# Folding the gate and output weights of a recurrent decoder into its context

**Profiler page.** How to read it: one execution, slowest core, us unless ns; L and a number is a source line. 1 busy time by engine, 2 the same in 40 slices (tenths; PEclk the granted TensorE clock), 3 DMA queues, 4 the chain that set the end, 5 groups by cost and what they waited for, 6 DMA issues and landing times.

```text
span 1490.8 us, 36942 instructions
## 1 busy us (share of the span) xinstructions
PE 1221.2 (82%) x14073; PEld 831.7 (56%) x14073; DVE 635.6 (43%) x2239; ACT 362.5 (24%) x1255; POOL 227.6 (15%) x424
## 2 busy tenths in 40 slices
PE   2899999999999999988789999996067768988881
PEld 1588888888888888833344444442033333455550
DVE  3544444444444444444612222222658866431223
ACT  2122222222222222201022222221057730013330
POOL 0000000000000000000411111112733301012214
PEclk9755555555555555559989999998579989999995
DMA  8000000000000000012179999995600030029986
GB/s 209 5 0 0 0 0 0 0 0 0 0 0 0 0 0 0 0 42 79 69 273 353 356 340 369 346 355 203 184 3 0 0 141 22 36 93 318 307 295 191
DMA packets 64255, 171.04 MB, mean 115 GB/s; under 512 B 8293, under 2 KB 24485, under 8 KB 57574
## 3 DMA queue, kind: packets, MB, share of 16 engines
q1 hardware_dynamic: 54150, 137.70, 25.8%
q0 software_dynamic: 10080, 33.04, 7.8%
HBM read 143.94 MB, written 26.77 MB: 115 GB/s over the span
## 4 chain that ended last, share of the span: by engine, by line
PE 62%; DVE 12%; DMA 11%; issue 4%; ACT 4%; POOL 3%; SPq 3%; DVEq 0%; POOLq 0%; ACTq 0%
PE bank L1185 10%; PE bank L1058 8%; DMA region<-in_w 7%; PE bank L1199 5%; PE bank L1083 4%; PE bank L1125 4%; PE bank L1038 4%; PE bank L1064 4%; PE bank L1075 3%; PE bank L1036 3%; PE bank L1142 3%; POOL hidT L818 3%; PE bank L1052 2%; PE bank L1067 2%; PE bank L1061 2%
## 5 line engine op out<-in xcount | busy, mean ns | idle before, releaser
L1185 PE MATMUL bank<-region,xgT 128*128 128x512 f32 (+1 forms) x624 | 233.7, 518 | 21.6 <-DMA region<-in_w 21.0
L1185 PEld LDWEIGHTS bank<-region,xgT 128*128 128x128 f32 x624 | 113.5, 192 | 102.0 <-issue 83.1
L1036 PE MATMUL bank<-al,region 128*128 128x16 f16 x2080 | 124.9, 175 | 17.2 <-DVE al L506 17.2
L671 DVE SCALAR_TENSOR_TENSOR ga<-gth,bank 128x256 f32<-128x256 f32 (+1 forms) x78 | 28.7, 368 | 257.9 <-ACT gth L931 257.9
L1058 PE MATMUL bank<-va,th 128*16 128x2 f32 x4096 | 119.5, 166 | 21.0 <-ACT th L888 21.0
L1058 PEld LDWEIGHTS bank<-va,th 128*16 128x16 f32 x4096 | 114.0, 103 | 38.0 <-ACT th L888 38.0
L811 POOL DMA_INDIRECT xg<-hid_d,tli x78 | 74.3, 952 | 385.8 <-PE bank L1178 353.2
L1036 PEld LDWEIGHTS bank<-al,region 128*128 128x128 f16 x2080 | 108.7, 104 | 38.1 <-DVE al L506 35.7
L1199 PE MATMUL bank<-region,zT 128*128 128x512 f32 x250 | 121.9, 600 | 0.9 <-DVE zT L678 0.9
L1038 PE MATMUL bank<-al,region 128*128 128x16 f16 x2080 | 114.4, 174 | 0.0
L1038 PEld LDWEIGHTS bank<-al,region 128*128 128x128 f16 x2080 | 106.1, 104 | 0.0
(11 more groups left out here) (211 smaller groups left out, 1900.9 us busy)
## 6 DMA issues: line engine op xcount, KB each, us to landing
region<-in_w SPq DMA_DIRECT2D x47, 1024.0 KB, 6.7
region<-in_w SPq DMA_DIRECT2D x78, 512.0 KB, 8.0
y_d<-ob SPq DMA_DIRECT2D x78, 256.0 KB, 5.6
region<-in_w SPq DMA_DIRECT2D x31, 256.0 KB, 6.6
hid_d<-hid SPq DMA_DIRECT2D x16, 256.0 KB, 3.7
region<-in_s SPq DMA_DIRECT2D x3, 1024.0 KB, 4.9
xres<-in_x SPq DMA_DIRECT2D x8, 256.0 KB, 4.1
region<-comb_d SPq DMA_DIRECT2D x2, 1024.0 KB, 13.3
```

The costliest lines, as they stand in the source:

```text
L1036: ins = t.matmul(dst, toep[:, w], al2[:, 0, :], start=(u in FIRST), stop=False)
L1185: ins = t.matmul(bank[2 + b.par][:, 0:2 * I], xgT[b.par][:, c, :], wbuf1[b.slot][:, c, 0:2 * I], start=(c == 0), stop=(c == HC - 1))
```

**Timings so far.**

| | before |
|---|---|
| median of 3 runs | 1485.11 us (1483.75 to 1488.92) |
| span of the profiled execution | 1490.8 us |
| TensorE busy, whole span | 1221.2 us (82%) |
| VectorE, ScalarE busy | 635.6 us, 362.5 us |
| gate products L1083 | 512 passes, 66.2 us busy |
| location evictions L468 | 130, 62.7 us busy |

**Reference program.**

```python
def step(carry, tgt):
    s, c, alpha = carry
    f = conv1d(alpha, conv_w)                      # 10 filters, 101 taps
    e = va . tanh(enc_proj + (s @ Wa_s.T)[:, None, :] + f @ Wa_f.T + ba)
    e = where(mask, e, -1e30)
    alpha_new = softmax(e)
    g = einsum('bt,btd->bd', alpha_new, hbatch)    # context, weighted
    y = tanh(g @ L_gy_w.T + L_gy_b + s @ L_sy.T) @ L_yy_w.T + L_yy_b
    rec = tgt @ L_ys.T + s @ L_ss.T + g @ L_gs_w.T + L_gs_b
    ig, fg, cg, og = split(rec, 4)
    c_next = sig(fg) * c + sig(ig) * tanh(cg)
    s_next = sig(og) * tanh(c_next)
    return (s_next, c_next, alpha_new), y

x = x + tanh(g_xattn[0]) * decoder(ctx_1024, layernorm(x), ...)
x = x + tanh(g_ffn[0])   * mixture_of_16_experts_top_4(layernorm(x))
x = x + tanh(g_xattn[1]) * attention(layernorm(x), ctx_1024, mask)
x = x + tanh(g_ffn[1])   * mixture_of_16_experts_top_2(layernorm(x))
```

**Patch.** Ahead of the loop the context is multiplied by the gate and output weights (`cwh`, 128 x 2 x 8 x 320, two 16-bit parts, scaled by its largest absolute value), so the context products of the loop give the gates without `gT` and the products on it. The gates stand on 128 partitions, two side by side, with the target part and the state part added in the same bank. The state is split into two 16-bit parts on two halves of the partitions (`sst`), its weights into three (`ws3`). The attention is placed by two products with a scaled pattern (`dn`) in place of the transposition. The location products form three groups, and the third runs behind the state product; two of their evictions move between the additions of the state term. Behind the loop the output term comes from the attention history (`ahist`) and `cwh`. The diff, cut to its core:

```diff
-GROUPS = [(0, 10), (10, 32)]
-
-CHUNKS = [(0, 5), (5, 10), (10, 18), (18, 25), (25, 32)]
+GROUPS = [(0, 10), (10, 24), (24, 32)]
+
+CHUNKS = [(0, 5), (5, 10), (10, 17), (17, 24), (24, 32)]
...
+        SW, EB, AT, SE = bank[1][:, 0:B], bank[3], bank[4], bank[6][0:B, 0:1]
+        GT = bank[5][:, 0:2 * 3 * B].rearrange("p (q s b) -> p q s b", q=2, s=3)
...
+            for j in range(8):
+                v.wait_ge(s["cw_used"], j + 1)
+                ins = v.tensor_reduce(cabs[:, j:j + 1], ctxw[:, j, :], AX.X, ALU.max, apply_absolute_value=True)
+            link(ins)
+            v.tensor_reduce(cscale[:, :], cabs[:, :], AX.X, ALU.max).then_inc(s["cmax_in"], 1)
+            v.wait_ge(s["cmax_mm"], 1)
+            link(v.tensor_reduce(crow[:, :], bank[1][0:1, 0:P], AX.X, ALU.max))
+            v.tensor_scalar(crow[:, :], crow[:, :], 1e-3, None, ALU.max).then_inc(s["cmax_in"], 1)
+            v.wait_ge(s["cmax_mm"], 2)
+            link(v.tensor_copy(cmax[:, :], bank[1][:, 0:1]))
+            link(v.reciprocal(cscale[:, :], cmax[:, :]))
+            v.tensor_scalar(tscale[:, :], cmax[:, :], 0.5 / (WTOP * PSCALE), None, ALU.mult)
+            v.tensor_scalar(yscale[:, :], cmax[:, :], 1.0 / (WTOP * PSCALE), None, ALU.mult)
+            v.tensor_scalar(gscale[:, :], cscale[:, :].broadcast_to([P, 2]), WTOP * PSCALE, None, ALU.mult)
+            link(v.tensor_scalar(ctxw[:, :, :], ctxw[:, :, :], cscale[:, 0:1], WTOP, ALU.mult, ALU.mult))
+            v.tensor_scalar(gscale[0:HS, 1:2], gscale[0:HS, 1:2], 2.0, None, ALU.mult).then_inc(s["cw_rdy"], 1)
...
+            v.tensor_scalar(ws[:, 0:P], ws[:, 0:P], 0.5 / PSCALE, None, ALU.mult)
+            v.tensor_scalar(lsyT[UP, :], lsyT[UP, :], gscale[UP, 0:1], 0.5 / PSCALE, ALU.mult, ALU.mult)
+            for n, g in enumerate((P, P + 2 * HS)):
+                v.tensor_scalar(ws[:, g:g + 2 * HS], ws[:, g:g + 2 * HS], gscale[:, 0:1], 0.5 / PSCALE, ALU.mult, ALU.mult)
             link(v.memset(nmax[:, :], 0.0))
+            link(v.tensor_scalar(ws[:, P + 2 * HS:P + 3 * HS], ws[:, P + 2 * HS:P + 3 * HS], 2.0, None, ALU.mult))
+            link(v.tensor_copy(ws3[:, 0, :], ws[:, :]))
+            link(v.tensor_tensor(wsr[:, :], ws[:, :], ws3[:, 0, :], ALU.subtract))
+            link(v.tensor_copy(ws3[:, 1, :], wsr[:, :]))
+            v.tensor_tensor(ws3[:, 2, :], wsr[:, :], ws3[:, 1, :], ALU.subtract)
...
+            v.wait_ge(s["cw_used"], 9)
+            v.tensor_tensor(cwh[:, 1, :, :], ctxw[:, :, :], cwh[:, 0, :, :], ALU.subtract).then_inc(s["cw_rdy"], 1)
...
-            v.wait_ge(s["loc_rdy"], 2)
-            for n in range(2):
-                link(encoder_location(n))
+            v.wait_ge(s["loc_a"], 1)
+            link(encoder_location(0))
             base = ch[0]
-            PER = 4
-            UA = GROUPS[1][0]
+            PER = 7
             with v.Fori(0, L // 2) as l2:
                 for l in (2 * l2, 2 * l2 + 1):
                     k = [0]
@@ -482,53 +499,59 @@
                         k[0] += 1
                         ins.then_inc(s["dchain"], 1)
 
-                    def clink(ins):
-                        note(ins)
-                        v.wait_ge(s["dchain"], base + l * PER + k[0])
-
-
-                    v.wait_ge(s["sw_rdy"], l + 1)
-                    for n, (u0, u1) in enumerate(CHUNKS):
-                        if u0 == UA:
-                            v.wait_ge(s["dchain"], base + l * PER)
+                    def noted(back=0):
+                        v.wait_ge(s["dchain"], base + l * PER + k[0] - back)
+
+                    def add_state(n):
+                        u0, u1 = CHUNKS[n]
                         sl = slice(u0 * B, u1 * B)
                         v.tensor_tensor(pact[:, sl].rearrange("p (u b) -> p u b", b=B),
                                         encloc[:, sl].rearrange("p (u b) -> p u b", b=B),
                                         SW.unsqueeze(1).broadcast_to([P, u1 - u0, B]), ALU.add).then_inc(s["pact_rdy"], 1)
+
+                    v.wait_ge(s["sw_rdy"], l + 1)
+                    noted()
+                    add_state(0)
+                    add_state(1)
+                    v.wait_ge(s["loc_b"], l + 1)
+                    note(encoder_location(1))
+                    noted()
+                    add_state(2)
+                    v.wait_ge(s["loc_c"], l + 1)
+                    note(encoder_location(2))
+                    add_state(3)
+                    noted()
+                    add_state(4)
                     v.wait_ge(s["eb_rdy"], l + 1)
                     v.tensor_reduce(nmax[:, :], EB[0:B, 0:T], AX.X, ALU.max, negate=True).then_inc(s["nmax_rdy"], 1)
                     v.wait_ge(s["p_rdy"], l + 1)
-                    clink(v.reciprocal(rinv[:, :], psum_e[:, :]))
-                    v.tensor_scalar(pn[0:B, :].rearrange("p (r t) -> p r t", r=2), prob[:, :].unsqueeze(1).broadcast_to([B, 2, T]),
-                                    rinv[:, 0:1], PSCALE, ALU.mult, ALU.mult).then_inc(s["r_rdy"], 1)
+                    note(v.reciprocal(rinv[:, :], SE))
+                    noted()
+                    v.tensor_scalar(dn[:, :], cn("spread", B), rinv[:, 0:1], PSCALE, ALU.mult, ALU.mult).then_inc(s["d_rdy"], 1)
 
                     v.wait_ge(s["at_rdy"], l + 1)
-                    v.tensor_copy(al2[:, 0, :], AT[:, 0:B]).then_inc(s["al_rdy"], 1)
-                    halves = [(slice(h * T, (h + 1) * T), slice(h * 8, (h + 1) * 8)) for h in range(2)]
-                    for r_, b_ in halves:
-                        v.tensor_copy(ae[r_, 0, b_], AT[r_, b_])
+                    v.wait_ge(s["ahist_rdy"], l + 1)
+                    v.tensor_copy(al2[:, 0, :], AT[:, 0:2 * B]).then_inc(s["al_rdy"], 1)
                     v.wait_ge(s["al_rdy"], 2 * l + 1)
-                    for r_, b_ in halves:
-                        ins = v.tensor_tensor(ae[r_, 1, b_], AT[r_, b_], al2[r_, 0, b_], ALU.subtract)
-                    ins.then_inc(s["ae_rdy"], 1)
-                    v.tensor_tensor(al2[:, 1, :], AT[:, 0:B], al2[:, 0, :], ALU.subtract).then_inc(s["al_rdy"], 1)
+                    v.tensor_tensor(al2[:, 1, :], AT[:, 0:2 * B], al2[:, 0, :], ALU.subtract).then_inc(s["al_rdy"], 1)
                     v.wait_ge(s["gt_rdy"], l + 1)
-                    v.wait_ge(s["ghist_rdy"], l + 1)
-                    v.tensor_reduce(gT[:, :], GT[:, 0:2 * B].rearrange("p (s b) -> p b s", s=2), AX.X,
-                                    ALU.add).then_inc(s["gT_rdy"], 1)
-                    v.wait_ge(s["loc_rdy"], 2 * l + 3)
+                    v.tensor_reduce(gsum[:, :, :], GT.rearrange("p q s b -> p q b s"), AX.X, ALU.add).then_inc(s["gs_rdy"], 1)
+                    v.wait_ge(s["loc_a"], l + 2)
                     note(encoder_location(0))
 
-                    v.wait_ge(s["tg_rdy"], 2 * l + 1)
-                    v.scalar_tensor_tensor(la[:, :], tg[:, 0, :], 1.0, tg[:, 2, :], ALU.add, ALU.mult)
-                    clink(v.scalar_tensor_tensor(lb[:, :], tg[:, 1, :], 1.0, c2[:, :], ALU.add, ALU.mult))
-                    v.scalar_tensor_tensor(c2[:, :], lb[:, :], 0.5, la[:, :], ALU.mult, ALU.add).then_inc(s["c2_rdy"], 1)
-                    v.wait_ge(s["tg_rdy"], 2 * l + 2)
+                    v.wait_ge(s["tg_rdy"], l + 1)
+                    v.scalar_tensor_tensor(la[UP, :], tg[0:HS, 0, :], 1.0, tg[0:HS, 1, :], ALU.add, ALU.mult)
+                    note(v.scalar_tensor_tensor(lb[UP, :], tg[UP, 0, :], 1.0, c2[UP, :], ALU.add, ALU.mult))
+                    noted()
+                    v.scalar_tensor_tensor(c2[UP, :], lb[UP, :], 0.5, la[UP, :], ALU.mult, ALU.add).then_inc(s["c2_rdy"], 1)
+                    note(v.tensor_scalar(og[UP, :], tg[UP, 1, :], 1.0, PSCALE, ALU.add, ALU.mult))
+                    noted()
                     v.wait_ge(s["tc_rdy"], l + 1)
                     v.wait_ge(s["shist_rdy"], l + 1)
-                    v.scalar_tensor_tensor(s2[:, :], tg[:, 3, :], 1.0, tc[:, :], ALU.add, ALU.mult).then_inc(s["s_rdy"], 1)
-                    v.wait_ge(s["loc_rdy"], 2 * l + 4)
-                    note(encoder_location(1))
+                    v.tensor_tensor(sst[UP, :], og[UP, :], tc[UP, :], ALU.mult)
+                    note(v.tensor_tensor(s2[UP, :], og[UP, :], tc[UP, :], ALU.mult))
+                    noted()
+                    v.tensor_tensor(sst[0:HS, :], s2[UP, :], sst[UP, :], ALU.subtract).then_inc(s["s_rdy"], 1)
...
+                g.wait_ge(s["al_rdy"], 2 * l + 2)
+                g.tensor_copy(ahist[:, l, :, :], al2[:, :, B:2 * B]).then_inc(s["ahist_rdy"], 1)
...
+            for j in range(8):
+                c.wait_ge(s["cw_mm"], j + 1)
+                c.copy(ctxw[:, j, :], bank[4 + j % 4][:, 0:NG]).then_inc(s["cw_used"], 1)
+            c.wait_ge(s["cw_rdy"], 2)
+            c.copy(cwh[:, 0, :, :], ctxw[:, :, :]).then_inc(s["cw_used"], 1)
...
                     c.activation(prob[:, :], EB[0:B, 0:T], ACT.Exp, bias=nmax[:, 0:1],
```

(176 more changed lines are left out.)

26 lines of the change are left out of this document (6 added, 20 removed).

**Forecast.** The prediction took latency around the loop's closed ring of TensorE, VectorE and ScalarE as the bound: -0.65 us a step, -42 us over 64 steps, plus perhaps 5 us around the loop, from 1490 us to 1448 us, range 1424 to 1472.

**Outcome.** New time over old: 0.973, so faster.

The changed kernel takes 1447.14 us, the median of four runs (1446.0 to 1448.91), against 1485.86 us for the kernel before in runs beside it: a ratio of 0.973, 95% interval 0.9712 to 0.9749. That is 38.7 us less.

The account below looks back on a forecast made before the run.

Parts of the forecast that it names:

- a loop that shrinks by 42 us: TensorE's recurrent loop, 64 steps of about 9.13 us: five stretch changes sum to -0.65 us a step, -42 us in all.
- 5 us of new work around it: Outside the loop: folding the context ahead and many small history products behind cost perhaps 5 us, partly under the loads.
- the ring: Each loop step, a closed ring through TensorE, VectorE and ScalarE: latency around it counts, not busy time; -0.65 us a step.
- The score products come later: State product to the end of the score products, 3.07 us before: about as late as before, +0.1 us a step.
- The two evictions: Location evictions of groups two and three, on VectorE between the additions: estimated at 0.45 and 0.35 us.
- the last stretch: End of the context products to the next state product, 2.59 us before: about 2.15 us, -0.45 us a step.
- The 16-bit state product: State product on TensorE: three 16-bit passes should save about 0.3 us over the 0.59 us product.
- The two terms around the context products: Attention's first copy to the context products: about -0.35 us; context products growing from 24 to 32: +0.25 us.
- The way to a slower kernel: VectorE adds about 0.8 us a step instead of 0.1, set-up 10 us: 1493 us; slower had a chance of 0.07.
- the granted clock would be 0.50 in the loop: TensorE's granted clock in the recurrent loop: still at 0.50 after the change.

**Why the predicted time was right, and which step was not.**

The forecast was 1448 us (1424 to 1472), from a loop that shrinks by 42 us and 5 us of new work around it. The time was 1447.14 us. The loop came out near its size, 37 us, while the 5 us around it had the wrong sign: 38.7 less 37 leaves about 2 us saved there. The two misses, 5 us short and 7 us over, offset each other in the total, so that the number came out within 1 us is luck; that the loop gained about what it did is not.

**The main cause: the gate products left the ring.** Each of the 64 steps is a closed chain of latencies, and in the kernel before the separate products with the gate weights held it for 0.99 us. The chain of waits of the kernel before:

```profile
339.04 0.80 PE bank L1075 x24
339.84 0.22 PE bank L1038 x8
340.17 0.99 PE bank L1083 x8
```

L1083 is those products (L1075 the context products, L1038 location products); the gates' tanh waited for them, and so did the 22 location places behind them in TensorE's queue, which the next state product followed. With the weights folded into the context, the context products deliver the gates at once: 32 products in 1.01 us where 24 took 0.80 us. With products of the size of the gate products put back into the changed kernel, their results unused and the gates' tanh made to wait for them, it took 1510.74 us, 63.6 us more, and 25 us more than the kernel before. So to be without them is worth about 64 us in the changed ring, and all else that the change does, the larger context products included, costs 25 us of that. What the parts of this rest do singly was tried for two of them, the third location group and the 16-bit state product, and not for the new way to place the attention.

**Where the rest of the 64 us went.** The prediction said that from the end of the context products to the next state product 0.45 us would be saved; it was 0.39 us by the chain (2.59 to 2.20), and 0.32 us by the starts on the timeline. This is the largest miss inside the step. Without the 0.99 us the other links of that stretch grew. The sum takes 0.26 us over 96 elements where it took 0.19 us over 32. In the kernel before the tanh of three gates ran beneath the products of the fourth, so the first cell operation followed the gate products by 0.06 us; now it starts 0.48 us after the gate sum is there, behind a tanh of 0.32 us and one location eviction of 0.38 us on VectorE. The cell operations take 0.10 us longer up to the new cell value, and two more operations on VectorE split the state, 0.30 us. In return the state product no longer waits for location products: before, it started 0.18 us after the new state was there (342.18 to 342.36), now 0.05 us after its split (337.34 to 337.39).

**The score products come later, as forecast.** Counted from the state product, they were to end 0.1 us later, because two location evictions now stand between VectorE's additions; it was 0.15 us by the chain and 0.08 us by the starts on the timeline. The two evictions, estimated at 0.45 and 0.35 us, took 0.44 and 0.34 us. What the forecast did not say is that this was avoidable: TensorE idles 1.13 us ahead of the state product, room for the eight places that were moved behind it (16 products, started 0.027 us apart). With two location groups again, and the rest as changed, the kernel took 1435.88 us. The third group cost 11 us: the forecast counted the going of the long second group among the savings of the last stretch.

**The 16-bit state product** was to save 0.3 us on TensorE, with the split of the state as a cost of the last stretch. With a 32-bit product put back for it, the kernel took 1459.84 us, so it saves 12.7 us. It takes 0.26 us in place of 0.62 us, and 0.22 us of that goes to the split.

**The two terms around the context products.** The forecast had the stretch from the attention's copy to the context products fall by 0.35 us, as four small VectorE operations go. It did: the first context product starts 0.49 us after the copy (333.70 to 334.19), where it was 0.84 us. And it had the 32 context products cost 0.25 us more; they cost 0.20 us more. Its price of 0.033 us a product is the 0.80 us of the 24 divided by their number, and so holds a share of the 0.17 us that the last one takes from start to end. The starts are 0.027 us apart in both kernels: (0.80 - 0.17) / 23 before, (1.01 - 0.17) / 31 after. The Trainium skill, "TensorE: Matmul & The Clock Gate", section "Wait — 56ns, not 53.3ns?", states that starts of matmuls come no closer than about 25 ns however few their columns; the trace agrees, with 27 ns for four columns. The chain of waits, which shows the context products only from the end of the location product ahead of them, would make these two changes -0.21 and +0.06 us.

**The step that failed: the work around the loop.** It was sized at about +5 us; by the medians it came out at about -2 us. In the profile the first softmax maximum comes at 59.0 us, 4.1 us earlier than before, and in the three kernels with one part put back at 59.9 to 60.9 us, so 2 to 4 us earlier; the end of the decoder stayed as it was (7.63 us before, 7.70 us after, for the products over the histories). The products of the context with the weights, their scaling and their split did lengthen the work of the first 40 us (VectorE 14.58 to 23.15 us, TensorE 9.77 to 15.59 us), but the loads of the weights were waited for anyway. That wait ended at 35.65 us instead of 38.48; one of the loads of before, the 512 KB of `ctxP`, is gone, and whether that is why was not tried. Two windows of each kernel, the last stretch of that wait and the start of the target products, show what else happened (start and end, length, busy us and count of TensorE, its weight loads, VectorE, ScalarE and GpSimd, then granted clock, DMA share and GB/s). Before:

```profile
28.00:39.50 11.50, 0.00 (x0) 0.00 (x0) 0.98 (x10) 3.81 (x2) 0.00 (x0) 0.61 0.83 153
39.60:44.00 4.40, 4.40 (x5) 1.85 (x6) 4.37 (x2) 1.04 (x1) 0.00 (x0) 0.50 0.00 2
```

After:

```profile
32.00:39.50 7.50, 6.36 (x32) 5.00 (x32) 7.04 (x21) 4.42 (x9) 0.00 (x0) 0.67 0.65 133
39.70:44.00 4.30, 4.28 (x10) 2.00 (x11) 2.98 (x2) 3.49 (x2) 0.00 (x0) 1.00 0.00 0
```

Before, TensorE did nothing from 28.0 to 39.5 us and then began the target products at a granted clock of 0.50, 5 passes in 4.40 us. After, the delayed layernorm puts the transpositions of the hidden rows into that stretch, and the target products begin at 1.00, 10 passes in 4.30 us. Together they take 13.99 instead of 16.24 us, and 13.98 to 13.99 us in the three kernels with one part put back. Their last eviction is one operation of 0.82 us instead of two of 0.74 and 0.77, and only 24 of the 32 places are wanted ahead of the first step. That the clock follows from the idle time is read from these windows and was not tried by itself.

**A sum in the forecast.** The way to a slower kernel was put at 1493 us, with 0.7 us more a step and a set-up of 10 us in place of 5. Added up, that is 1448 + 45 + 5 = 1498 us. Nothing else rests on it.

**What to carry to other kernels.**

In a loop whose steps depend on one another, count the links of the ring, not the busy time: folding one product into an operand that is known ahead removed 0.99 us of latency a step, while 114 us less busy TensorE gave 39 us. When a link goes, look again at what the others hide behind: the tanh that ran beneath the old products, and the location products that were moved to shorten a queue which no longer ended last, became costs (the move alone 11 us). Work added while an engine waits for loads may cost nothing, and may even find that engine at a higher clock afterwards, as the target products did here (granted clock 1.00 in place of 0.50). And read the length of a row of matmuls from their starts: the chain of waits hid 0.14 us of the context products beneath the products ahead of them.

**What the runs showed that was not expected.**

That the granted clock would be 0.50 in the loop was forecast; that it stays there while TensorE counts as busy for 529.80 of 582 us before the change, and 416.27 of 544 us after, was not explained. In the target products of the changed kernel it was 1.00. Why the loop stays at the lower level was not tried.

The tanh of the gates over 128x32 elements, read from a tile with its scale in a tile, took 0.32 us (L916); the one before over 64x48, read from an accumulation bank with a constant scale, took 0.20 us (L893). The cell's tanh, 64x16 from a tile with a constant scale, took 0.21 us (L918). Which of the differences costs the 0.12 us was not tried.

The executions differ behind the loop, where the code of the changed kernel and of the three with one part put back (two location groups, the 32-bit state product, the gate products) is the same: 850.5, 854.4, 853.8 and 849.4 us from the last softmax maximum to the end. Differences of 3 to 5 us in the total need the steps of the loop themselves to be read.
